# A decoder layer on eight cores: the last projection's bias written to its banks by ScalarE, the second half's attention projection moved ahead of group 0's last one, VectorE's tail in another order

## The chip, the cores and the metric

The kernel runs on all 8 cores of one Trainium2 chip, each core with its own sixteen sequences and a copy of the weights. A time is the device time in microseconds of the slowest core, for one execution.

## What is computed

A post-norm decoder layer over x of 128 sequences, 64 positions and 128 channels (16 sequences on each core):

```python
x = layernorm(x + mamba(x))                  # selective scan: 256 inner channels, 16 states
x = layernorm(x + cross_attention(x, ctx))   # 16 heads of 8 channels, mask, Wo, bo
h = ((x @ weight) @ aux_weight1) @ aux_weight2
x = layernorm(x + tanh(h + bias))            # the last projection
```

The change lies wholly in the last two lines, and in the projection Wo of the line ahead of them. The three weights of the last projection are multiplied into one matrix, `w_ffn`, early in the kernel.

## The kernel before

A core's sequences are two groups (g 0 and 1) of 8 sequences, 512 rows each: 4 tiles of 128 rows by 128 channels. Some 150 us go to the scan, 32 steps of it, in which group 0's attention is interleaved. What is left behind the scan is group 0's second layer norm and last projection, and for group 1 everything from the scan's output on. Group 1 is worked there in parts: part a is tiles 0 and 1, part b tiles 2 and 3.

Each engine has its own program, in the order in which the source issues it. TensorE's is a table, `WORK`: for each step a list of jobs (name, group, PSUM bank). The last entry, step 33, is the tail. Its jobs that matter here: `atra`/`atrb` transpose the attention output of a part, `woa`/`wob` multiply it by Wo, `x2tr` transposes the normalised rows that go into the last projection (group 0 whole, then `x2tra`, `x2trb`), and `ffn`, `ffna`, `ffnb` are the last projections. Before a job writes a bank it waits until the job that had the bank last has been read (`claim`, `released`). A job ends with an increment of `work_ready`, so readers wait for its place in the table.

ScalarE copies each transposed block from PSUM to SBUF (`copy`, `copy_rows`), and takes the tanh. VectorE adds the residual (`add_residual`, line 1079), takes mean and variance (`statistics`, lines 1052 to 1064, which ends with `var_eps`), and normalises group 1 (`normalise`, line 1071). GpSimd takes the root, a power of -0.5 (`deviation`, line 1334), and normalises group 0's x2.

The bias comes in two ways. For group 0, VectorE adds it when it reads the bank (`add_ffn_bias`, line 1084) and writes the sum to SBUF, where ScalarE's tanh (line 815) works in place. For group 1, TensorE lays it into the banks ahead of the projection: at the job `x2tra` it first issues two matmuls on zeros that only keep it busy (`KEEP_WARM`, line 435), then two matmuls of a row of ones with a row of the bias (`begin_rows`, line 461), and `ffna` and `ffnb` add to these.

VectorE's tail is written out by hand. `statistics` takes a function `between`, called after the statistics of the tiles and before they are aggregated. With it, the normalisation of part a stands between the statistics and the aggregation of part b, in the second layer norm (normalisation into `b_rep`) and in the third (into `ctx_in`, which goes to the output). The sum of group 0's x2 and its tanh (line 1251) stands behind part b's `var_eps`, then part b is normalised, and the third layer norm's statistics of group 0 (w 2) and of group 1 (w 3) follow. The outputs are stored in three pieces: group 0, part a, part b.

Of the kernel before, what the change touches and what calls it, by code (L numbers as in the profile page):

```python
# [6 lines left out]
def decoder_layer(nc, t, out_dram):  # L7
# [4 lines left out]
    B, S, D = t["x"].shape  # L12
    P = 128
# [43 lines left out]
    def copies(pair):  # L57
# [41 lines left out]
             ("atrb", 1, 7), ("ffn", 0, 5), ("wob", 1, 4), ("x2tra", 1, 2), ("ffna", 1, 0), ("x2trb", 1, 6), ("ffnb", 1, 1)],  # L99
# [14 lines left out]
    def tiles_in(part):  # L114
# [4 lines left out]
    KEEP_WARM = {("raw0", 0): ("raw0", 0, 2), ("pv1", 0): ("pv1", 0, 2), ("pv2", 0): ("pv2", 0, 2), ("pv3", 0): ("pv3", 0, 4),  # L119
                 ("x2tra", 1): ("x2tra", 1, 2)}  # L120

    BEGUN = {("pt6", 0): ((1, "outpa"), (1, "outpb")), ("x2tra", 1): ((1, "ffna"), (1, "ffnb"))}
# [19 lines left out]
    with ctx:  # L142
# [12 lines left out]
        ones = sb("ones", [1, P])  # L155
# [99 lines left out]
        hb_ready, x1_biased, x2_ready, f_ready = sem("hb_ready"), sem("x1_biased"), sem("x2_ready"), sem("f_ready")  # L255
        f_summed = sem("f_summed")
# [174 lines left out]
        def _(pe):  # L431
# [24 lines left out]
            def begin_rows(name, g):  # L456

                part = name[-1] if name[-1] in PARTS else ""
                bank = claim(name, g)
                if name.startswith("ffn"):  # L460
                    mm(bank[:, rows_in(part)], ones[:, :], ffn_rep[0:1, :].unsqueeze(1).to_broadcast([1, len(PARTS[part]), D]),
                       start=True, stop=False, skip_group_check=True)
                else:
                    rows_of(bank, x_in[:, g, :, :], part, True)
                    released(pe, "y0", g)
                    projected(bank, g, 0, part)
# [13 lines left out]
            def work(name, g):  # L480
# [3 lines left out]
                if (name, g) in KEEP_WARM:  # L484
                    *place, count = KEEP_WARM[name, g]
                    spare = claim(*place)
                    for _ in range(count):
                        warm_up(spare)
                for later, begun in BEGUN.get((name, g), ()):
                    begin_rows(begun, later)  # L490
# [162 lines left out]
                if kind == "ffn":  # L653
                    if g == 0:
                        released(pe, "ffw", 0)
                    released(pe, "x2tr" + part, g)
                    rows_times(bank, x2T, w_ffn[:, :], part, g == 0)
# [53 lines left out]
        def _(act):  # L711
# [98 lines left out]

            def tanh_ffn(g, part=""):
                tiles = tiles_in(part)
                if g == 0:
                    released(act, "ffn", 0)
                    A(f[:, :, :], f[:, :, :], ACT.Tanh).then_inc(f_ready, 1)
# [113 lines left out]
            copy_rows("atr", 1, "a", attT)  # L929
            copy("x2tr", 0, x2T[:, :])  # L930
            copy_rows("atr", 1, "b", attT)
            tanh_ffn(0)
            copy_rows("x2tr", 1, "a", x2T)
# [9 lines left out]
        def _(dve):  # L943
# [139 lines left out]
            def add_ffn_bias():  # L1083
                read_out(V.tensor_tensor(f[:, :, :], rows("ffn", 0), ffn_rep[:, :].unsqueeze(1).to_broadcast([P, NP, D]), ALU.add),
                         "ffn", 0)

# [85 lines left out]
            const(V.memset(ones[:, :], 1.0))  # L1172
# [85 lines left out]
            statistics(3, f1, "b", lambda: normalise(3, f1, o[:, 1, :, :], o_ready["a"], "a"))  # L1258
# [111 lines left out]
DVE_WARM, DVE_ONES, DVE_SPREAD, DVE_VEC, DVE_SKIP, DVE_ZERO, DVE_A, DVE_CONSTS = 1, 5, 8, 12, 14, 16, 17, 18  # L1370
# [31 lines left out]
```

## Time and profile before

| what | us |
|---|---|
| median of the 2 runs shown (192.72 and 193.8) | 193.26 |
| the profiled execution | 193.83 |
| its span, on the slowest core (core 3) | 192.3 |
| spans of the eight cores | 187.8 to 192.3 |
| VectorE busy, over the span | 158.0 (82%) |
| TensorE busy | 154.3 (80%) |
| GpSimd busy | 134.1 (70%) |
| ScalarE busy | 104.7 (54%) |

The span is the stretch from the first to the last instruction of one core; the time of an execution has some launch and end around it, 1.5 us here. The busy shares are means over stages with different limits and say little of the tail, which is the last 20 us. In the trace a float32 matmul of 128 columns appears as two records (x8 is four matmuls), and the names of a tile are cut at a digit, so `x` in the trace can be `x1` or `x2`, and `ps` is all of PSUM.

### The profile page before, as it was taken

To read this page: it belongs to the slowest core of one execution; us is meant where nothing else is said; L and a number is where in the kernel's file an instruction comes from. 1 tells how busy PE (TensorE), PEld (TensorE's weight loads), DVE (VectorE), ACT (ScalarE), POOL (GpSimd) and SP (SyncE) were. 2 spreads that over 40 slices of the span, in tenths; PEclk is the share of its full clock that TensorE was granted. 3 is DMA by queue.
4 is the path that set the end of the run, shared out by engine and by line. 5 is a ranking of instruction groups with operands and counts; after the bars stand their busy time and mean duration, and the time that the engine had idled before them with its cause. 6 is when DMAs were issued, how large, how long until landed. Compare 5 with 4: busy or idle time off the path is not lost.

```text
span 192.3 us, 3278 instructions; the slowest of 8 cores (187.8 to 192.3 us)
## 1 busy us (share of the span) xinstructions
PE 154.3 (80%) x836; PEld 67.9 (35%) x836; DVE 158.0 (82%) x257; ACT 104.7 (54%) x169; POOL 134.1 (70%) x80
## 2 busy tenths in 40 slices
PE   6998999998559299677918995999976799999720
PEld 2535443322003114033602232243741543688410
DVE  6197479899899999899699999999988659934673
ACT  2674365755388856875626668194760113952250
POOL 7764045479999999999799999999964237001231
PEclk9986788888867658676775787688888858886975
DMA  4810389969861078811699100000110000000003
GB/s 93 226 27 14 111 160 205 254 166 201 186 187 39 2 146 219 284 37 23 179 231 205 50 2 0 0 3 5 22 28 4 0 2 0 3 3 0 0 0 113
DMA packets 15872, 16.49 MB, mean 86 GB/s; under 512 B 4839, under 2 KB 9646, under 8 KB 15854
## 3 DMA queue, kind: packets, MB, share of 16 engines
q1 hardware_dynamic: 15572, 16.26, 34.6%
q8 instruction: 7, 0.11, 0.2%
q14 instruction: 11, 0.09, 0.2%
q10 hardware_dynamic: 282, 0.02, 0.1%
HBM read 6.71 MB, written 0.66 MB: 38 GB/s over the span
## 4 chain that ended last, share of the span: by engine, by line
PE 30%; POOL 24%; issue 17%; DVE 14%; DMA 6%; ACT 3%; SPq 3%; DVEq 1%; POOLq 0%; ACTq 0%
POOL dbu L1297 14%; POOL st L1305 7%; PE ps L621 4%; DVE st L1028 4%; PE ps L628 3%; SPq L321 3%; PE ps L639 3%; DMA dt_rep<-dt 3%; PE ps L686 3%; DMA u_rep<-u 3%; PE ps L435 3%; PE ps L476 2%; PE ps L612 2%; PE ps L470 2%; PE ps L448 2%
## 5 line engine op out<-in xcount | busy, mean ns | idle before, releaser
L1028 DVE TENSOR_TENSOR_SCAN st<-ps,dbu 128x512 f32<-128x512 f32 x64 | 74.7, 1207 | 4.1 <-POOL dbu L1297 1.8
L1297 POOL TENSOR_TENSOR dbu<-u_rep,b_rep 128x1024 f32<-128x1024 f32 x30 | 70.2, 2360 | 4.8 <-DMA u_rep<-u 4.8
L737 ACT ACTIVATE ps<-dt_rep,a_rep 128x504 f32<-128x504 f32 x60 | 40.4, 684 | 22.9 <-DVE st L1028 22.4
L686 PE MATMUL ps<-st,ysel 128*32 128x512 f32 (+1 forms) x130 | 33.3, 788 | 8.5 <-POOL st L1305 7.5
L1305 POOL TENSOR_TENSOR st<-st,c_rep 128x1024 f32<-128x1024 f32 x14 | 33.0, 2355 | 1.7 <-DVE st L1028 1.6
L1334 POOL TENSOR_TENSOR rstd<-var_eps,minus_half 128x2 f32<-128x2 f32 (+1 forms) x9 | 7.8, 861 | 33.1 <-DVE var_eps L1064 33.1
L1036 DVE TENSOR_TENSOR st<-st,ps 128x1024 f32<-128x1024 f32 x17 | 20.3, 1193 | 0.0
L686 PEld LDWEIGHTS ps<-st,ysel 128*32 128x32 f32 x130 | 4.5, 119 | 29.1 <-issue 28.8
L1101 DVE TENSOR_REDUCE nmax<-ps 128x16 f32<-128x1024 f32 (+1 forms) x9 | 9.8, 1090 | 1.8 <-PE ps L621 1.8
L621 PE MATMUL ps<-k_bd,qT 64*64 64x512 f32 x64 | 10.7, 746 | 0.0
L1340 POOL TENSOR_TENSOR dbu<-dbu,b_rep 128x512 f32<-128x512 f32 x2 | 2.5, 1266 | 10.4 <-ACT dbu L725 10.4
L435 PE MATMUL ps<-warm 128*128 128x512 bf16 x20 | 7.7, 519 | 2.1 <-DVE warm L1168 1.5
L550 PE MATMUL ps<-h,w_x 128*96 128x512 f32 x8 | 5.6, 796 | 4.4 <-DVE h L989 3.9
L746 ACT ACTIVATE ps<-c_rep 128x512 f32<-128x512 f32 x14 | 8.3, 591 | 1.7 <-DVE st L1036 1.7
L533 PE MATMUL ps<-xTp,w_conv 128*128 128x512 f32 x16 | 9.0, 713 | 0.0
L725 ACT ACTIVATE prT<-ps 128x512 f32<-128x512 f32 x8 | 4.6, 597 | 7.8 <-PE ps L628 7.8
L669 PE MATMUL ps<-h,skip 128*128 128x512 f32 x8 | 5.8, 821 | 3.6 <-DVE yg L1044 3.6
L448 PE MATMUL ps<-ident,x 128*128 128x128 f32 x12 | 3.2, 406 | 4.3 <-DVE x L1071 4.3
L980 DVE SCALAR_TENSOR_TENSOR prT<-ps,vec,prT 128x488 f32<-128x488 f32 (+2 forms) x6 | 4.3, 732 | 2.7 <-ACT prT L755 2.3
L470 PEld LDWEIGHTS ps<-w_out,yg 128*128 128x128 f32 x32 | 5.5, 248 | 2.4 <-issue 2.3
L612 PE MATMUL ps<-maskneg,identb 128*128 128x512 bf16 x16 | 6.3, 485 | 0.0
L470 PE MATMUL ps<-w_out,yg 128*128 128x128 f32 x32 | 5.6, 332 | 0.7 <-DVE yg L1044 0.7
(168 smaller groups left out, 270.1 us busy)
## 6 DMA issues: line engine op xcount, KB each, us to landing
dt_rep<-dt SPq DMA_DIRECT2D x16, 256.0 KB, 4.6
u_rep<-u SPq DMA_DIRECT2D x16, 256.0 KB, 5.0
c_rep<-bc_rows SPq DMA_DIRECT2D x8, 256.0 KB, 4.1
b_rep<-bc_rows SPq DMA_DIRECT2D x7, 256.0 KB, 3.6
x_in<-in_x_dram SPq DMA_DIRECT2D x2, 256.0 KB, 5.4
w_conv<-in_L_attn_conv_w_dram SPq DMA_DIRECT2D x1, 512.0 KB
ctx_in<-in_ctx_dram SPq DMA_DIRECT2D x2, 256.0 KB, 3.5
k_bd<-kT SPq DMA_DIRECT2D x32, 16.0 KB
```

The lines of the kernel that those rows point to most:

```text
L435: mm(bank, warm[:, :], warm[:, :].unsqueeze(1).to_broadcast([P, NP, P]), start=True, stop=True)
L470: last = mm(bank[:, i * D:(i + 1) * D], yg[:, c, i * P:(i + 1) * P], w_out[:, c, :], start=False, stop=c == NH2 - 1, skip_group_check=True)
L533: last = mm(bank, w_conv[:, tap, c * P:(c + 1) * P], xTp[:, g, :, tap:tap + S], start=False, stop=tap == KC - 1)
L612: mm(banks[half], identb[:, :], maskneg[:, :].unsqueeze(1).to_broadcast([P, HP, S]), start=True, stop=False, skip_group_check=True)
L621: last = mm(banks[half][b * S:(b + 1) * S, :], qT[heads, (2 * c + b) * S:(2 * c + b + 1) * S], k_bd[heads, 2 * c + b, :, :], start=False, ...
L686: last = mm(ps[j * C32:(j + 1) * C32, Y_BANK, cols], ysel[:, :], st[:, states(s), c * R + cols.start:c * R + cols.stop], start=False, stop ...
L737: A(da[:, c, :].rearrange("p (b s) -> p b s", b=NB)[:, :, 1:], src.rearrange("p (b s) -> p b s", b=NB)[:, :, 1:], ACT.Exp, scale=a_rep[:, ...
L1028: V.tensor_tensor_scan(st[:, states(s), c * R:(c + 1) * R], da[:, c, :], dbu[:, s % NDB, c * R:(c + 1) * R], 0.0, ALU.mult, ALU.add).then_ ...
L1036: V.tensor_tensor(both, both, ps[:, C_BANK, :].unsqueeze(1).to_broadcast([P, 2, R]), ALU.mult).then_inc(cs_ready, 1)
L1101: V.tensor_reduce(top, src, AX.X, ALU.max, negate=True).then_inc(max_ready, 1)
L1297: Q.tensor_tensor(dbu[:, s % NDB, :].rearrange("p (c r) -> p c r", c=2), u_rep[:, first:first + 2, :], b_rep[:, q, :].unsqueeze(1).to_broa ...
L1305: Q.tensor_tensor(both, both, c_rep[:, q, :].unsqueeze(1).to_broadcast([P, 2, R]), ALU.mult).then_inc(cs_pool, 1)
```

## The change

The bias now lies in the banks of all three projections before they start, and ScalarE writes it there: a copy of `ffn_rep`, the bias on all partitions, to the bank (`seed_bias`). Ahead of that TensorE multiplies zeros into each of these banks (`CLEAR`), and the seed waits for it: 512 columns for group 0's bank ahead of `woa`, 256 columns each for the banks of `ffna` and `ffnb` ahead of `atrb`. The projections wait for the seed and add to it. VectorE's bias add for group 0 goes, and ScalarE's tanh reads the bank itself. The two warming matmuls and the two matmuls with the row of ones go, and so does the row of ones. In the table, `atrb` moves ahead of `x2tr`, and `wob` ahead of `ffn`. ScalarE copies in that order. VectorE no longer normalises part a between statistics and aggregation of part b, but behind them, in both layer norms; the sum with group 0's tanh waits for the bank's release in place of the old semaphore.

```diff
-             ("pv2", 1, 0), ("atra", 1, 1), ("pv3", 1, 2), ("woa", 1, 3), ("x2tr", 0, 6),
-             ("atrb", 1, 7), ("ffn", 0, 5), ("wob", 1, 4), ("x2tra", 1, 2), ("ffna", 1, 0), ("x2trb", 1, 6), ("ffnb", 1, 1)],
+             ("pv2", 1, 0), ("atra", 1, 1), ("pv3", 1, 2), ("woa", 1, 3),
+             ("atrb", 1, 7), ("x2tr", 0, 6), ("wob", 1, 4), ("ffn", 0, 5), ("x2tra", 1, 2), ("ffna", 1, 0), ("x2trb", 1, 6), ("ffnb", 1, 1)],
...
-                 ("x2tra", 1): ("x2tra", 1, 2)}
...
-    BEGUN = {("pt6", 0): ((1, "outpa"), (1, "outpb")), ("x2tra", 1): ((1, "ffna"), (1, "ffnb"))}
+    BEGUN = {("pt6", 0): ((1, "outpa"), (1, "outpb"))}
+    CLEAR = {("woa", 1): (("ffn", 0),), ("atrb", 1): (("ffna", 1), ("ffnb", 1))}
+    CLEARED = [job for jobs in CLEAR.values() for job in jobs]
...
-        ones = sb("ones", [1, P])
...
-                if name.startswith("ffn"):
-                    mm(bank[:, rows_in(part)], ones[:, :], ffn_rep[0:1, :].unsqueeze(1).to_broadcast([1, len(PARTS[part]), D]),
-                       start=True, stop=False, skip_group_check=True)
...
+                for later, gg in CLEAR.get((name, g), ()):
+                    cleared_part = later.removeprefix("ffn")
+                    mm(claim(later, gg)[:, rows_in(cleared_part)], warm[:, :],
+                       warm[:, :].unsqueeze(1).to_broadcast([P, len(PARTS[cleared_part]), P]),
+                       start=True, stop=True, skip_group_check=True).then_inc(cleared, 1)
...
                     released(pe, "x2tr" + part, g)
-                    rows_times(bank, x2T, w_ffn[:, :], part, g == 0)
+                    pe.wait_ge(bias_seeded["ffn" + part], 1)
+                    rows_times(bank, x2T, w_ffn[:, :], part, False)
...
+            def seed_bias(name, g):
+
+                act.wait_ge(cleared, 1 + CLEARED.index((name, g)))
+                tiles = tiles_in(name.removeprefix("ffn"))
+                A(ps[:, bank_of(name, g), :].rearrange("p (i d) -> p i d", i=NP)[:, tiles, :],
+                  ffn_rep[:, :].unsqueeze(1).to_broadcast([P, tiles.stop - tiles.start, D]), ACT.Copy).then_inc(bias_seeded[name], 1)
...
                 if g == 0:
-                    released(act, "ffn", 0)
-                    A(f[:, :, :], f[:, :, :], ACT.Tanh).then_inc(f_ready, 1)
+                    ins = A(f[:, :, :], held("ffn", 0).rearrange("p (i d) -> p i d", i=NP), ACT.Tanh)
+                    read_out(ins, "ffn", 0)
...
             copy_rows("atr", 1, "a", attT)
+            seed_bias("ffn", 0)
+            copy_rows("atr", 1, "b", attT)
             copy("x2tr", 0, x2T[:, :])
-            copy_rows("atr", 1, "b", attT)
+            seed_bias("ffna", 1)
             tanh_ffn(0)
+            seed_bias("ffnb", 1)
...
-            def add_ffn_bias():
-                read_out(V.tensor_tensor(f[:, :, :], rows("ffn", 0), ffn_rep[:, :].unsqueeze(1).to_broadcast([P, NP, D]), ALU.add),
-                         "ffn", 0)
...
             statistics(1, x1[:, 1, :, :], "a")
-            add_ffn_bias()
             add_residual(1, "b")
-            statistics(1, x1[:, 1, :, :], "b", lambda: normalise(1, x1[:, 1, :, :], x2_last, x2_ready, "a"))
-            dve.wait_ge(f_ready, 1)
+            statistics(1, x1[:, 1, :, :], "b")
+            normalise(1, x1[:, 1, :, :], x2_last, x2_ready, "a")
+            released(dve, "ffn", 0)
             V.tensor_tensor(f[:, :, :], x2[:, :, :], f[:, :, :], ALU.add).then_inc(f_summed, 1)
...
-            statistics(3, f1, "b", lambda: normalise(3, f1, o[:, 1, :, :], o_ready["a"], "a"))
+            statistics(3, f1, "b")
+            normalise(3, f1, o[:, 1, :, :], o_ready["a"], "a")
             normalise(3, f1, o[:, 1, :, :], o_ready["b"], "b")
```

TensorE's tail before, from `woa` on (`attT` is the transposed attention output, `x2` the rows of group 0, `b_rep` those of group 1):

```order
L476 MATMUL ps<-wT,attT 128x128 x2
L448 MATMUL ps<-ident,x2 128x128 x4
L448 MATMUL ps<-ident,att 128x128 x2
L476 MATMUL ps<-w_ffn,x2T 128x128 x4
L476 MATMUL ps<-wT,attT 128x128 x2
L435 MATMUL ps<-warm 128x512 x2
L461 MATMUL ps<-ffn_rep,ones 128x256 x2
L448 MATMUL ps<-ident,b_rep 128x128 x2
```

The same place after the change (`warm` is a block of zeros, L488 the clearing matmuls):

```order
L488 MATMUL ps<-warm 128x512
L473 MATMUL ps<-wT,attT 128x128 x2
L488 MATMUL ps<-warm 128x256 x2
L449 MATMUL ps<-ident,att 128x128 x2
L449 MATMUL ps<-ident,x2 128x128 x4
L473 MATMUL ps<-wT,attT 128x128 x2
L473 MATMUL ps<-w_ffn,x2T 128x128 x4
L449 MATMUL ps<-ident,b_rep 128x128 x2
```

The second `wT,attT` (`wob`) stands one place ahead of `w_ffn,x2T` (`ffn`), where it stood one place behind, and three clearing matmuls take the place of the four that stood ahead of `b_rep`.

ScalarE's tail before, from the copy of part a's attention output on:

```order
L822 ACTIVATE attT<-ps 128x256
L725 ACTIVATE x2T<-ps 128x512
L822 ACTIVATE attT<-ps 128x256
L815 ACTIVATE f<-f 128x512
L822 ACTIVATE x2T<-ps 128x256
```

And after (L818 are the seeds):

```order
L832 ACTIVATE attT<-ps 128x256
L818 ACTIVATE ps<-ffn_rep 128x512
L832 ACTIVATE attT<-ps 128x256
L728 ACTIVATE x2T<-ps 128x512
L818 ACTIVATE ps<-ffn_rep 128x256
L824 ACTIVATE f<-ps 128x512
L818 ACTIVATE ps<-ffn_rep 128x256
L832 ACTIVATE x2T<-ps 128x256
```

The copy of part b's attention output changes places with that of group 0's rows, and the seeds stand ahead of both, ahead of the tanh and behind it.

VectorE's tail before, from the end of part a's statistics on:

```order
L1064 TENSOR_SCALAR var_eps<-mv 128x2
L1084 TENSOR_TENSOR f<-ps,ffn_rep 128x512
L1079 TENSOR_TENSOR x1<-ps,x1 128x256
L1052 BN_STATS stats<-x1 128x6 x2
L1071 TENSOR_SCALAR b_rep<-x1,mv,rstd 128x128 x2
L1060 MEMSET unused 128x4
L1062 BN_AGGR mv<-stats 128x2 x2
L1064 TENSOR_SCALAR var_eps<-mv 128x2
L1251 TENSOR_TENSOR f<-x2,f 128x512
L1071 TENSOR_SCALAR b_rep<-x1,mv,rstd 128x128 x2
```

And after:

```order
L1077 TENSOR_SCALAR var_eps<-mv 128x2
L1092 TENSOR_TENSOR x1<-ps,x1 128x256
L1065 BN_STATS stats<-x1 128x6 x2
L1073 MEMSET unused 128x4
L1075 BN_AGGR mv<-stats 128x2 x2
L1077 TENSOR_SCALAR var_eps<-mv 128x2
L1084 TENSOR_SCALAR b_rep<-x1,mv,rstd 128x128 x2
L1259 TENSOR_TENSOR f<-x2,f 128x512
L1084 TENSOR_SCALAR b_rep<-x1,mv,rstd 128x128 x2
```

The bias add is gone, and the first normalisation moved from between statistics and aggregation to behind `var_eps`. The third layer norm's normalisation of part a moves in the same way.

## Rows read from the trace of the kernel before

**Rows 1.** chain that ended last, in order of time: start us, us, what

```profile
175.87 0.61 ACT x2T L725
...
176.61 2.21 PE ps L476 x12
...
179.07 0.43 DVE x L1079
...
189.49 0.35 DVE ctx_in L1071
```

**Rows 2.** timeline, core 3, 174 to 180: start, us, engine line op out<-in xcount

```profile
174.06 0.85 PE L476 MATMUL ps<-wT,attT 128*128 128x128 f32 x4
...
174.71 1.06 PE L448 MATMUL ps<-ident,x 128*128 128x128 f32 x4
...
175.56 0.63 PE L448 MATMUL ps<-ident,att 128*128 128x128 f32 x2
...
176.36 0.38 ACT L822 ACTIVATE attT<-ps 128x256 f32<-128x256 f32 x1
...
176.61 1.75 PE L476 MATMUL ps<-w_ffn,x2T 128*128 128x128 f32 x8 [0.41 <-ACT x2T L725]
...
178.19 0.61 PE L476 MATMUL ps<-wT,attT 128*128 128x128 f32 x4
178.46 0.69 DVE L1084 TENSOR_TENSOR f<-ps,ffn_rep 128x512 f32<-128x512 f32 x1 [1.77 <-PE ps L476]
...
178.63 0.59 PE L435 MATMUL ps<-warm 128*128 128x512 bf16 x2
...
179.24 0.63 ACT L815 ACTIVATE f<-f 128x512 f32<-128x512 f32 x1 [2.51 <-DVE f L1084]
```

**Rows 3.** windows, 175 to 176: PE, PEld, DVE, ACT, POOL busy, granted clock, DMA, GB/s

```profile
175.00:176.00 1.00, 1.00 (x6) 0.79 (x4) 0.88 (x3) 0.14 (x1) 0.00 (x0) 0.50 0.00 0
```

**Rows 4.** timeline, core 3, 179.5 to 185, VectorE, GpSimd, ScalarE

```profile
179.59 0.48 DVE L1052 BATCH_NORM_STATS2 stats<-x 128x6 f32<-128x128 f32 x2
...
180.85 0.17 DVE L1064 TENSOR_SCALAR var_eps<-mv 128x2 f32<-128x2 f32 x1
180.95 0.69 DVE L1251 TENSOR_TENSOR f<-x,f 128x512 f32<-128x512 f32 x1
181.16 1.04 POOL L1334 TENSOR_TENSOR rstd<-var_eps,minus_half 128x2 f32<-128x2 f32 x1 [3.60 <-DVE var_eps L1064]
...
182.31 0.60 DVE L1071 TENSOR_SCALAR b_rep<-x,mv,rstd 128x128 f32<-128x128 f32 x2 [0.66 <-POOL rstd L1334]
182.54 0.38 ACT L818 ACTIVATE x<-ps 128x256 f32<-128x256 f32 x1 [0.92 <-PE ps L476]
...
184.41 0.43 DVE L1120 TENSOR_TENSOR x<-b_rep,x 128x256 f32<-128x256 f32 x1
```

**Rows 5.** timeline, core 3, 186 to 190, VectorE and GpSimd

```profile
186.41 0.42 DVE L1120 TENSOR_TENSOR x<-b_rep,x 128x256 f32<-128x256 f32 x1
186.62 0.77 POOL L1334 TENSOR_TENSOR rstd<-var_eps,minus_half 128x2 f32<-128x2 f32 x1 [0.91 <-DVE var_eps L1064]
186.94 0.48 DVE L1052 BATCH_NORM_STATS2 stats<-x 128x6 f32<-128x128 f32 x2
187.49 0.60 DVE L1071 TENSOR_SCALAR ctx_in<-x,mv,rstd 128x128 f32<-128x128 f32 x2
...
188.02 0.17 DVE L1062 BATCH_NORM_AGGREGATE mv<-stats 128x2 f32<-128x6 f32 x1
...
188.68 0.70 POOL L1334 TENSOR_TENSOR rstd<-var_eps,minus_half 128x2 f32<-128x2 f32 x1 [1.30 <-DVE var_eps L1064]
```

**Rows 6.** part 5 of the page: ScalarE's copy from SBUF to PSUM

```profile
L746 ACT ACTIVATE ps<-c_rep 128x512 f32<-128x512 f32 x14 | 8.3, 591 | 1.7 <-DVE st L1036 1.7
```

**Rows 7.** timeline, core 1: woa and normalisation b

```profile
171.23 0.82 PE L476 MATMUL ps<-wT,attT 128*128 128x128 f32 x4
...
178.50 0.60 DVE L1071 TENSOR_SCALAR b_rep<-x,mv,rstd 128x128 f32<-128x128 f32 x2 [0.66 <-POOL rstd L1334]
```

More of the change, by code:

```diff
@@ L117, in decoder_layer @@
     END = max(WORK) + 1
-    KEEP_WARM = {("raw0", 0): ("raw0", 0, 2), ("pv1", 0): ("pv1", 0, 2), ("pv2", 0): ("pv2", 0, 2), ("pv3", 0): ("pv3", 0, 4),
-                 ("x2tra", 1): ("x2tra", 1, 2)}
-    BEGUN = {("pt6", 0): ((1, "outpa"), (1, "outpb")), ("x2tra", 1): ((1, "ffna"), (1, "ffnb"))}
+    KEEP_WARM = {("raw0", 0): ("raw0", 0, 2), ("pv1", 0): ("pv1", 0, 2), ("pv2", 0): ("pv2", 0, 2), ("pv3", 0): ("pv3", 0, 4)}
+    BEGUN = {("pt6", 0): ((1, "outpa"), (1, "outpb"))}
+    CLEAR = {("woa", 1): (("ffn", 0),), ("atrb", 1): (("ffna", 1), ("ffnb", 1))}
+    CLEARED = [job for jobs in CLEAR.values() for job in jobs]
     JOBS = [(name, g, (bank, bank + 1) if name[:2] == "sc" else (bank,)) for s in sorted(WORK) for name, g, bank in WORK[s]]
@@ L254, in decoder_layer @@
         acc_ready, tapped, h_ready, c_early = sem("acc_ready"), sem("tapped"), sem("h_ready"), sem("c_early")
-        hb_ready, x1_biased, x2_ready, f_ready = sem("hb_ready"), sem("x1_biased"), sem("x2_ready"), sem("f_ready")
-        f_summed = sem("f_summed")
+        hb_ready, x1_biased, x2_ready = sem("hb_ready"), sem("x1_biased"), sem("x2_ready")
+        cleared = sem("ffn_banks_cleared")
+        f_summed, bias_seeded = sem("f_summed"), {name: sem(f"{name}_seeded") for name in ("ffn", "ffna", "ffnb")}
         less_half, shift_ready, y_gated = sem("less_half"), sem("shift_ready"), sem("y_gated")
@@ L459, in begin_rows @@
                 bank = claim(name, g)
-                if name.startswith("ffn"):
-                    mm(bank[:, rows_in(part)], ones[:, :], ffn_rep[0:1, :].unsqueeze(1).to_broadcast([1, len(PARTS[part]), D]),
-                       start=True, stop=False, skip_group_check=True)
[L463 to L466, printed above, removed]
+                rows_of(bank, x_in[:, g, :, :], part, True)
+                released(pe, "y0", g)
+                projected(bank, g, 0, part)
             def projected(bank, g, c, part):
@@ L1171, in _ @@
             const(V.memset(one_half[:, :], 0.5))
-            const(V.memset(ones[:, :], 1.0))
             assert count["consts"] == DVE_ONES
@@ L1369 @@
 ACT_CONSTS = 2
-DVE_WARM, DVE_ONES, DVE_SPREAD, DVE_VEC, DVE_SKIP, DVE_ZERO, DVE_A, DVE_CONSTS = 1, 5, 8, 12, 14, 16, 17, 18
+DVE_WARM, DVE_ONES, DVE_SPREAD, DVE_VEC, DVE_SKIP, DVE_ZERO, DVE_A, DVE_CONSTS = 1, 4, 7, 11, 13, 15, 16, 17
 WARMING = 8
```

## The prediction

> **What bounds the kernel now.** I read the page of the slowest core (core 3) first, then the chain of waits for its last 20 us, then the timeline of those microseconds by engine, then the granted clock and two other cores for the same place. All but one memset of the change lies after 172 us of a 192.3 us span, so the long scan stage ahead of it (VectorE and GpSimd take turns there) is out of the question. In the chain [rows 1] the reader is to see four links: ScalarE's copy of group 0's transposed rows, then 2.21 us of TensorE without a break, then VectorE's add of the second half's attention projection at 179.07, and from there VectorE and GpSimd alternating to the end. The timeline [rows 2] shows why TensorE is in it: it runs in order, and the last projection of group 0 (176.61, 1.75 us) stands ahead of the second half's attention projection (178.19, 0.61 us). The input of the latter, ScalarE's copy at 176.36 of 0.38 us, was there at 176.74, so that projection waits 1.45 us for work that nothing needs yet. What follows the add is a chain of sums: statistics, GpSimd's root, normalisation [rows 4, 5], 10.4 us from 179.07 to 189.49.
>
> The profiled execution took 193.83 us, of which 192.3 are the span; the median of the runs shown is 193.26. I work out a difference and take it from the median. 2% of it is 3.9 us, about what a measurement of this kernel can tell from no change.
>
> **TensorE's new order.** I follow core 3 from its projection woa at 174.06 [rows 2], which now has the first clearing matmul (512 columns) ahead of it. Two matmuls of that size took 0.59, so one costs 0.3 at most, and at half the clock twice that; I take 0.25. The clock was granted at 0.50, that is 1.2 of 2.4 GHz, from about 175 on [rows 3]. Woa then issues from 174.31 to 174.96 (0.65, as before from 174.06 to 174.71). VectorE's first residual add moves by 0.25 and costs nothing: statistics and a root behind it were over long before the second add, and still are. The two clearing matmuls of 256 columns come next: 0.45 at that clock, to 175.41. They hide in part: the two transposes behind them need VectorE's last division, which allows them at about 175.1. Those transposes: the four of x2tr took 0.85 from start to next start, so two take 0.43, to 175.84, and their result stands 0.63 after their start, at 176.04. ScalarE answers 0.1 later (the transposes' end at 175.77, then 175.87 in rows 1) and copies for 0.38, to 176.52; TensorE could answer 0.14 later, at 176.66. But now x2tr stands between: 0.85, to 176.69. So the second projection starts at 176.7 where it started at 178.19, and VectorE's add follows its start by 0.88 as before, or by 1.2 if it too runs at half; I take 1.1: 177.8 against 179.07, **a gain of 1.25**. Bounds: with every matmul at half, clears of 0.45 twice, woa 1.0, transposes 0.43 and 0.85, projection 1.0 and 0.27 of answer, the add comes 4.4 after woa's old start, at 178.5, a gain of 0.6; with everything at the full clock it comes 2.95 after, at 177.0, a gain of 2.1.
>
> **ScalarE's three seeds.** Each is a copy out of SBUF into PSUM. The row for that kind of copy of 512 columns says 0.591 [rows 6]; the two of 256 columns I put at 0.38, like the copy at 176.36. The first runs from about 174.5 to 175.1, while ScalarE idled until 175.87, so it is hidden. The second falls between the x2T copy and the tanh, while TensorE multiplies; the third, behind the tanh, is done well before the next transposes, unless tanh is late, and then it delays x2T by up to 0.4. That lands on VectorE's add of part a, which waits at all only if its tanh comes over 1 us later. Price 0, and 0.4 without cover. What goes: VectorE's bias add of 0.69 (178.46), which was between the two residual adds but finished at 179.15 against a projection that came at the same time; it frees nothing by itself. The two warming matmuls and the two bias-row matmuls go from TensorE (178.63 on), off the chain. The memset of ones on one partition goes at the start, beside TensorE's first warming matmuls: 0, and without that cover a gain of about 0.17, as the smallest instructions of VectorE take (180.85 in rows 4).
>
> **Group 0's last projection is late now.** x2tr's result stands at 176.9, x2T is copied from 177.0 to 177.6, and the projection may start at 177.75; the other one has issued its matmuls by then. Its reader started 1.85 after its start (176.61 to 178.46). ScalarE's tanh, which now reads PSUM itself, starts at 179.6 and takes 0.63 (179.24): 180.23. VectorE's sum f follows at 180.3.
>
> **VectorE behind the add.** Counted from the add (T, 179.07 before): statistics end at 1.00 (179.59 and 0.48); without the normalisation in between, their aggregation starts after a wait for VectorE's own semaphore, 0.11 where an add and its statistics have one (186.83 to 186.94 in rows 5). That is 0.3 earlier than behind a normalisation of 0.60, so var_eps moves from 1.78 to 1.5 [rows 4], and normalisation a comes behind it, from 1.6 to 2.2. In new times that is 180.0. The sum f stands next, in front of normalisation b: it waits for the tanh to 180.3, ends at 181.0, and normalisation b starts there or 0.2 later: GpSimd's root for it, started at T+1.8 = 179.6, needs 0.70 to 1.04. Before, b started at 182.31. So of the 1.25 about **1.2 arrive here** (bounds: 0.6 with a tanh 0.6 later, 2.5 at the full clock). What now queues behind the new wait is all of VectorE's rest. Part a's transposes come some 0.7 later against T, but the tanh behind them ended at 182.92 and VectorE's add took it up at 184.41 [rows 4]: that slack of 1.5 covers it. From normalisation b to the last statistics all is as before.
>
> **The last reorder.** Before, normalisation a (187.49) of 0.60 stood ahead of aggregation and of the root that ends the chain [rows 5]. Now aggregation starts 0.11 after the statistics (187.42 to 187.53, before 188.02): **0.49 earlier**, at most. Part a's store starts 0.5 later, but is still issued a microsecond ahead of b's. Against it stands one thing: GpSimd's root of 0.70 now runs beside normalisation a. How such a pair behaves: beside VectorE's adds with two SBUF inputs the root took 0.77 and 1.04, and both times it ended 0.56 after the add did (186.83 to 187.39, 181.64 to 182.20) [rows 4, 5]; alone it took 0.70. By that pattern, normalisation a from about 187.96 to 188.56 would hold the root until 189.12 in place of 188.89, where it ended at 189.38 before, and 0.26 of the gain stays. Whether normalisation, with one SBUF input, holds it at all no row shows. I take 0.35, the middle.
>
> The Trainium skill (SBUF — State Buffer, Who interferes with whom) says that VectorE in a two-port mode, which a tensor_scalar may enter, or with two SBUF inputs, and GpSimd lock each other out of a shared port pair for a whole instruction. By that rule the last reorder gives 0.26 and no more, and the sum f would also stand still while the first root runs.
>
> **The sum:** 1.2 + 0.35 = 1.55. 193.83 - 1.55 = 192.3 for an execution like the profiled one; from the median 193.26 - 1.55 = **191.7 us**.
>
> **Rivals.** (1) *VectorE and GpSimd block each other.* The root behind normalisation a ends at 180.0 + 0.56 = 180.6, the sum f may only then start, normalisation b starts at 181.2, gain 1.1; with luck the other way round, the second tile of a waits for the root (0.7) and a's transposes with it. The last reorder gives 0.2 or less. 193.26 - 1.2 = 192.1. For it: the 0.56 twice. Against: no row has this pair of operations. That is the rule named above. Chance 0.2.
> (2) *The clock stays full.* The clearing matmuls keep TensorE busy where it fell to half. Then T is 2.95 and, with the tanh done early, normalisation b 5.7 after 174.06, at 179.8: gain 2.5 + 0.35, 190.4. For it: core 1 had such a tail, with 7.27 from woa at 171.23 to normalisation b at 178.50, against 8.25 on core 3 [rows 7]. Against: the fall on core 3 came while TensorE was busy. Chance 0.12.
> (3) *Slower: the clock is at half through the whole tail.* The warming pair is gone, and VectorE now waits for the tanh of a projection that runs late. At half, from woa: add at 4.4, x2T copied at 4.1, projection 2.05 (core 3's 1.75 and the 0.3 by which its end ran faster, my estimate) and 0.2 until it is read, tanh from 6.4 to 7.0, sum to 7.7, normalisation b at 7.7. On a core that had 8.25 this still gains; on one that had 7.27 it loses 0.45, of which the last reorder gives back 0.2 to 0.35. So it decides where the slowest core had its full clock before and loses it now: 193.26 + 0.2 = 193.5. Against: the slowest core of the profile ran at half already. Chance 0.08.
> (4) *The change doesn't shorten the chain*, as the slowest core is held elsewhere (a store, the scan stage): 193.2, chance 0.03; nothing in the chain speaks for it.
>
> **How the numbers follow.** Forecast 191.7 with 0.57, its own range 191.1 to 192.4. The rivals reach from 190.4 to 193.5; leaving out the upper one and half of the fast one gives 190.5 to 193.1. Faster by over 2% needs under 189.4, beyond every case here: 0.03. Slower by over 2% needs 197.1: 0.01. Within: 0.96.
>
> **What would show it.** Right: the second half's projection starts about 2.6 us after woa, not 4.1; the add T about 1.3 earlier; the sum f waits for the tanh; the last root starts 0.49 earlier relative to its statistics. Wrong: normalisation b no earlier than 8 us after woa; a last root of over 1 us; seeds that TensorE waits for; a part a tanh for which VectorE waits.

## The result, and the profile after

The changed kernel took 191.31 us (median of 11, 187.11 to 192.94) against 193.05 (10, 192.0 to 193.8). The ratio of that comparison is 0.977 [0.969, 0.986]: 2.3% less time, with an interval that reaches from 1.4 to 3.1%, where 0.8% was forecast. Two more comparisons of the same two kernels gave 0.9934 [0.9907, 0.9960] and 0.9986 [0.9763, 1.0210]. In nearly every execution, of either kernel, some cores run the scan at a lower granted clock of TensorE than others, and which and how many they are changes from one execution to the next. Of the changed kernel's executions in the first comparison only two, 189.71 and 187.11, count as fast, and its ratio rests on them.

The cores of the profiled execution show that (191.49 us, span 189.9 on core 2):

```profile
core 2: 189.9 us, clock 0.754
...
core 7: 183.7 us, clock 0.899
```

Windows of cores 2 and 7 over the end of the scan (columns as in [rows 3]). The program is the same, the clock is not; core 7 is further on in it, so its 30 us hold other instructions (285 records of TensorE against 222):

```profile
140.00:170.00 30.00, 26.84 (x222) 14.61 (x222) 22.22 (x52) 12.22 (x21) 10.37 (x10) 0.78 0.02 4
```

```profile
140.00:170.00 30.00, 24.79 (x285) 15.30 (x281) 22.96 (x58) 12.68 (x23) 10.38 (x10) 1.00 0.01 2
```

So cores are compared with cores of the same clock below: under 0.82 in the mean (most of the scan below full speed) and above. The table pools all executions whose cores are on record (those of the kernel before in the first comparison are not); the letters are those of the experiments.

| kernel | executions | mean us | mean span, cores under 0.82 (count) | above (count) |
|---|---|---|---|---|
| before | 89 | 192.89 | 189.81 (514) | 184.93 (198) |
| changed | 34 | 191.36 | 188.18 (182) | 183.72 (90) |
| E2 TensorE's order alone | 14 | 193.22 | 190.38 (76) | 185.98 (36) |
| E3 VectorE's order alone | 14 | 193.10 | 189.63 (88) | 184.37 (24) |
| E4 seeds alone | 11 | 192.91 | 189.67 (62) | 185.72 (26) |
| E5a changed, second norm in the old order | 7 | 191.32 | 188.25 (44) | 184.43 (12) |
| E5b changed, last norm in the old order | 10 | 191.41 | 188.31 (46) | 184.04 (34) |
| E6 changed, four warming matmuls | 12 | 190.62 | 187.46 (54) | 184.32 (42) |
| E7 as E6, second norm in the old order | 8 | 190.38 | 187.76 (32) | 183.68 (32) |
| E8 changed, two warming matmuls | 13 | 190.67 | 187.73 (58) | 184.32 (46) |

The changed kernel gains 1.53 us in the mean time, 1.63 on the cores of lower clock and 1.21 on the others. The spans scatter by 0.9 to 1.6 within a class (standard deviation), and the two cores of a pair (0 and 1, 2 and 3, 4 and 5, 6 and 7) were always in the same class, so a few tenths between rows of few executions mean nothing.

The timeline of core 2 from woa on; it answers to [rows 2], and line 488 is the clearing matmul, line 818 a seed:

```profile
172.64 0.43 PE L488 MATMUL ps<-warm 128*128 128x512 bf16 x1
...
172.90 0.96 PE L473 MATMUL ps<-wT,attT 128*128 128x128 f32 x4
...
173.66 0.63 PE L488 MATMUL ps<-warm 128*128 128x256 bf16 x2
...
174.08 0.63 PE L449 MATMUL ps<-ident,att 128*128 128x128 f32 x2
...
174.51 1.06 PE L449 MATMUL ps<-ident,x 128*128 128x128 f32 x4
...
175.36 1.17 PE L473 MATMUL ps<-wT,attT 128*128 128x128 f32 x4
...
176.51 1.13 PE L473 MATMUL ps<-w_ffn,x2T 128*128 128x128 f32 x8
176.64 0.42 DVE L1092 TENSOR_TENSOR x<-ps,x 128x256 f32<-128x256 f32 x1 [1.00 <-PE ps L473]
...
177.74 0.60 ACT L824 ACTIVATE f<-ps 128x512 f32<-128x512 f32 x1 [1.20 <-PE ps L473]
```

The second projection issues 2.46 after woa (172.90 to 175.36), where [rows 2] had 4.13 (174.06 to 178.19). The add is 4.00 behind the first new instruction; before, it was 5.01 behind woa [rows 1, 2]. Group 0's tanh is over at 178.34.

The same core further on, against [rows 4]:

```profile
178.26 0.60 DVE L1084 TENSOR_SCALAR b_rep<-x,mv,rstd 128x128 f32<-128x128 f32 x2
178.46 0.69 POOL L1343 TENSOR_TENSOR rstd<-var_eps,minus_half 128x2 f32<-128x2 f32 x1 [1.95 <-DVE var_eps L1077]
178.77 0.68 DVE L1259 TENSOR_TENSOR f<-x,f 128x512 f32<-128x512 f32 x1
...
179.00 0.41 PE L449 MATMUL ps<-ident,b_rep 128*128 128x128 f32 x2 [1.36 <-DVE b_rep L1084]
179.38 0.60 DVE L1084 TENSOR_SCALAR b_rep<-x,mv,rstd 128x128 f32<-128x128 f32 x2
...
180.15 1.20 PE L473 MATMUL ps<-w_ffn,x2T 128*128 128x128 f32 x4 [0.73 <-ACT x2T L832]
...
181.44 0.38 ACT L828 ACTIVATE x<-ps 128x256 f32<-128x256 f32 x1 [1.54 <-PE ps L473]
...
181.93 0.43 DVE L1129 TENSOR_TENSOR x<-b_rep,x 128x256 f32<-128x256 f32 x1 [0.38 <-ACT x L828]
...
184.28 0.43 DVE L1129 TENSOR_TENSOR x<-b_rep,x 128x256 f32<-128x256 f32 x1 [0.68 <-ACT x L828]
...
185.89 0.60 DVE L1084 TENSOR_SCALAR ctx_in<-x,mv,rstd 128x128 f32<-128x128 f32 x2
186.10 0.70 POOL L1343 TENSOR_TENSOR rstd<-var_eps,minus_half 128x2 f32<-128x2 f32 x1 [1.66 <-DVE var_eps L1077]
186.90 0.60 DVE L1084 TENSOR_SCALAR ctx_in<-x,mv,rstd 128x128 f32<-128x128 f32 x2 [0.40 <-POOL rstd L1343]
```

Three things are to be seen. The root at 178.46 took 0.69 where it took 1.04 [rows 4], and the sum f beside it 0.68: neither held the other. VectorE waits 0.38 and then 0.68 for the tanh of parts a and b; in [rows 4, 5] it waited for neither. And the last root took 0.70 beside a normalisation.

The projection behind the first wait took 1.20, at the half clock (windows of core 2):

```profile
178.00:179.00 1.00, 0.00 (x0) 0.03 (x1) 0.89 (x5) 0.62 (x2) 0.54 (x1) 1.00 0.00 0
...
180.00:181.00 1.00, 0.85 (x4) 0.88 (x5) 0.86 (x7) 0.00 (x0) 0.00 (x0) 0.50 0.00 0
```

TensorE had idled 1.36 us up to 179.00; from about 180 it is granted 0.50. The idle time alone does not decide it: it was 1.20 to 1.36 on all 24 profiled cores of the changed kernel, and part a's projection took 1.19 to 1.20 on seven of them and 0.68 on the rest. Nor does the half clock alone make VectorE wait: before, cores 0 and 4 ran that projection in 1.20 and 1.19, and VectorE did not wait there. On core 7, with its full clock there, the same add waits for nothing:

```profile
174.69 0.68 PE L473 MATMUL ps<-w_ffn,x2T 128*128 128x128 f32 x4 [0.73 <-ACT x2T L832]
...
175.48 0.38 ACT L828 ACTIVATE x<-ps 128x256 f32<-128x256 f32 x1 [1.03 <-PE ps L473]
...
175.92 0.17 DVE L1077 TENSOR_SCALAR var_eps<-mv 128x4 f32<-128x4 f32 x1
176.03 0.42 DVE L1129 TENSOR_TENSOR x<-b_rep,x 128x256 f32<-128x256 f32 x1
```

Times counted from woa (in kernels with clearing matmuls from the first of these, which stands ahead of it), from the timelines of the cores of each profile:

| us behind woa | second residual add | normalisation b | last normalisation | end of the span |
|---|---|---|---|---|
| before, full clock in the tail | 3.83 | 7.07 | 14.25 | 17.0 to 17.1 |
| before, half clock (core 0) | 5.12 | 8.36 | 15.54 | 18.4 |
| changed, full clock | 2.87 | 5.61 | 12.3 to 12.5 | 15.3 to 15.4 |
| changed, half clock (core 2) | 4.00 | 6.74 | 14.26 | 17.26 |

The two rows at half clock are one core each, and such cores differ: core 6 before had 5.90, 9.15, 16.33 and 19.07. In the mean of all profiled cores under 0.82 the add moves from 4.69 to 3.41 and the end from 17.90 to 16.34 (10 and 12 cores); on the others the end moves from 17.04 to 15.33 (6 and 12 cores).

### The profile page after: what moved, and what is told of

It is laid out like the page before. It is cut to its first block, busy times and chain, and to the rows that moved or that the text cites. A ratio compares the mean times of both kernels' runs of the same rounds, so it can differ in the third digit from the quotient of the medians.

```text
span 189.9 us, 3278 instructions; the slowest of 8 cores (183.4 to 189.9 us)
## 1 busy us (share of the span) xinstructions
PE 152.9 (81%) x833; PEld 68.4 (36%) x833; DVE 157.7 (83%) x255; ACT 105.8 (56%) x172; POOL 133.7 (70%) x80
## 4 chain that ended last, share of the span: by engine, by line
PE 38%; POOL 22%; issue 18%; DVE 10%; ACT 5%; DMA 3%; SPq 1%; DVEq 0%; POOLq 0%; ACTq 0%
POOL dbu L1306 13%; POOL st L1314 7%; PE ps L623 4%; PE ps L630 4%; DVE st L1041 3%; PE ps L641 3%; PE ps L689 3%; PE ps L473 3%; DMA u_rep<-u 3%; PE ps L436 3%; PE ps L449 2%; PE ps L523 2%; PE ps L520 2%; PE ps L614 2%; PE ps L467 2%
## 5 line engine op out<-in xcount | busy, mean ns | idle before, releaser
L1343 POOL TENSOR_TENSOR rstd<-var_eps,minus_half 128x2 f32<-128x2 f32 (+1 forms) x9 | 7.3, 807 | 32.4 <-DVE var_eps L1077 32.4
L436 PE MATMUL ps<-warm 128*128 128x512 bf16 x18 | 6.8, 513 | 2.1 <-DVE warm L1177 1.5
```

The source lines that it names most:

```text
L436: mm(bank, warm[:, :], warm[:, :].unsqueeze(1).to_broadcast([P, NP, P]), start=True, stop=True)
```

## The experiments

**The two kernels again.** The kernel before was compared with itself, and the changed kernel with it twice more, to see what the first ratio is made of.

> The kernel before, unchanged, with the clock of every core in every execution. Theory A (the change shortens the tail alone, and the rest of the 2.3% is which clock the chip granted to the stages ahead of the tail): here too some executions have cores whose mean clock is about 0.88 to 0.90 and whose spans are 4 to 6 us shorter than those at 0.75 to 0.78, and at a like clock a span is 1.5 to 2.5 us longer than in the changed kernel. Tail from woa's start to the start of the last normalisation 14.4 to 16.4 us. Theory B (the change itself lets the clock stay at full ahead of the tail): no core above 0.80 in any execution of this kernel. Ratio 1.00 by both.

> The changed kernel on the same chip. Theory A: tail from the first clearing matmul to the start of the last normalisation 12.3 to 14.3 us, 2.1 shorter on the mean of the cores, so a ratio of 0.985 to 0.993 where the clocks of both kernels are alike. Theory B: ratio below 0.98 again, with cores at 0.88 to 0.90 in this kernel alone.

> The changed kernel once more, as the yardstick of this call. Theory A (the shorter chain of the tail is all of the gain, and the rest of the first ratio came from executions in which the first 172 us ran at a higher clock): ratio 0.990 to 0.994, as it had when it was run again (0.9934). Rival B (the change itself brings those executions): ratio near 0.977 again. In the tail, on cores at the half clock, VectorE waits 0.3 to 0.7 for each tanh of parts a and b; on cores at the full clock it waits for neither.

Measured: the kernel before against itself 0.9977 [0.9945, 1.0009], with six of its eight profiled cores at a clock of 0.88 to 0.90 and spans of 183.2 to 187.1; so the kernel before has such cores too. The changed kernel 0.9934 and 0.9986, as given above. In the third comparison the kernel before had one execution of 188.76 with all eight cores at 0.86 to 0.91; the changed kernel's 187.11 in the first comparison had all eight at 0.88 to 0.91. Like against like that is 1.65 us less, from one execution each. The share of cores above 0.82 goes with the comparison, not with the kernel: in the third it was 0.39 before and 0.38 changed. Theory B, that the change brings that clock, falls.

**E2, TensorE's order alone** (table and ScalarE's copies; seeds and VectorE as before):

```diff
-             ("pv2", 1, 0), ("atra", 1, 1), ("pv3", 1, 2), ("woa", 1, 3), ("x2tr", 0, 6),
-             ("atrb", 1, 7), ("ffn", 0, 5), ("wob", 1, 4), ("x2tra", 1, 2), ("ffna", 1, 0), ("x2trb", 1, 6), ("ffnb", 1, 1)],
+             ("pv2", 1, 0), ("atra", 1, 1), ("pv3", 1, 2), ("woa", 1, 3),
+             ("atrb", 1, 7), ("x2tr", 0, 6), ("wob", 1, 4), ("ffn", 0, 5), ("x2tra", 1, 2), ("ffna", 1, 0), ("x2trb", 1, 6), ("ffnb", 1, 1)],
...
+            copy_rows("atr", 1, "b", attT)
             copy("x2tr", 0, x2T[:, :])
-            copy_rows("atr", 1, "b", attT)
```

> Only the order of TensorE and ScalarE is changed (atrb ahead of x2tr, wob ahead of the last projection of group 0); the bias stays where it was. Theory A by its steps: the add of the bias on VectorE stands ahead of the second residual add, and its projection is later by the 0.6 us of wob, so the residual add waits for it although its own projection is there; the tail gets longer by 0.3 to 0.9 us, ratio 1.001 to 1.005. Rival: TensorE's order is what counts, VectorE's add of the bias is in nobody's way: tail 1.0 to 1.5 shorter, ratio 0.992 to 0.995.

Measured: 1.0024 [0.9980, 1.0067]; the second add 4.59 behind woa at full clock (before 3.83) and 5.4 to 5.8 on three cores at half, so later, not earlier. Core 4:

```profile
173.51 1.17 PE L476 MATMUL ps<-wT,attT 128*128 128x128 f32 x4
...
174.56 1.82 PE L476 MATMUL ps<-w_ffn,x2T 128*128 128x128 f32 x8
...
176.48 0.69 DVE L1084 TENSOR_TENSOR f<-ps,ffn_rep 128x512 f32<-128x512 f32 x1 [2.59 <-PE ps L476]
...
177.09 0.41 DVE L1079 TENSOR_TENSOR x<-ps,x 128x256 f32<-128x256 f32 x1
```

The projection is done at 174.7, but VectorE's bias add stands ahead of the residual add and waits 2.59 us for group 0's projection, which is now the later of the two. The order is worth something only with the bias add gone.

**E3, VectorE's order alone** (the two reorders and the sum f; TensorE, bias as before):

```diff
-statistics(1, x1[:, 1, :, :], "b", lambda: normalise(1, x1[:, 1, :, :], x2_last, x2_ready, "a"))
+statistics(1, x1[:, 1, :, :], "b")
+normalise(1, x1[:, 1, :, :], x2_last, x2_ready, "a")
...
-statistics(3, f1, "b", lambda: normalise(3, f1, o[:, 1, :, :], o_ready["a"], "a"))
+statistics(3, f1, "b")
+normalise(3, f1, o[:, 1, :, :], o_ready["a"], "a")
```

> Only VectorE's order is changed, in both layer norms (part a normalised behind part b's statistics and not between). Theory A: the last root starts 0.49 earlier and part b of the second layer norm is normalised 0.0 to 0.3 earlier, tail 0.3 to 0.8 shorter, ratio 0.996 to 0.998. Rival, VectorE and GpSimd block each other: the root beside normalisation a takes 0.93 or more and the sum of group 0 takes over 0.69, tail 0.0 to 0.3 shorter. Rival, part a late: the tanh of part a comes 0.6 later, and where TensorE's clock is at half VectorE waits for it.

Measured: 0.9989 [0.9943, 1.0035]. Normalisation b stands 6.55 behind woa at full clock, 0.52 earlier, with a root of 0.70; four of the eight cores then wait 0.3 to 0.5 for part a's tanh and 0.6 for part b's. Where the add came at full clock, the end stands at 16.1 to 16.2 without such waits and at 16.8 to 17.1 with them (before 17.0 to 17.1). So the order alone gains 0.9 where TensorE keeps its clock, and most of it goes back where it does not.

**E4, the seeds alone** (clearing matmuls, seeds and tanh from PSUM; both orders as before):

> The seeds alone: ScalarE writes the bias and TensorE clears the banks, the bias add, the warming pair and the bias rows are gone, but TensorE, ScalarE and VectorE keep the order of the kernel before. My theory: the seeds free nothing by themselves, since the second attention projection still stands behind group 0's last one and the three clearing matmuls come on top: from the first clearing matmul to the second residual add 0.2 to 0.6 us longer than 3.83 (full clock) or 5.1 (half), the end of the tail the same or up to 0.6 later, ratio 1.000 to 1.003. Rival: VectorE's bias add of 0.69 was in the way: the add 0.3 to 0.7 earlier.

Measured: 0.9955 [0.9886, 1.0023]; second add 3.90 at full clock (before 3.83; 0.2 to 0.6 later was expected), end 17.1 (17.0 to 17.1). Alone they move next to nothing.

**E5, the changed kernel with one of VectorE's two normalisations back in its old order** (E5a the second layer norm, E5b the last; the lines of E3 turned round, one pair in each).

> The changed kernel with part a of the second layer norm normalised between part b's statistics and their aggregation again, as before; the third layer norm as changed. My theory: where TensorE's clock is at half, VectorE's two waits for part a's and b's tanh (0.38 and 0.68) come from part a's late normalisation; here part a's transposes come 0.6 earlier against the second residual add and both waits are under 0.1. Part b is normalised 0.3 later after the add (3.0 to 3.25, for 2.74), so on half-clock cores the last normalisation starts 13.5 to 13.9 after the first clearing matmul in place of 14.26, on full-clock cores 12.5 to 12.8 in place of 12.3 to 12.5; the slowest core is one at half, so ratio 0.988 to 0.993 against before, 0.002 to 0.003 under the changed kernel. Rival: the waits come from the projection's half clock alone: they stay above 0.3 and the tail grows by 0.3 on all cores.

> The changed kernel with the third layer norm's order of before. My theory: the last root starts 0.49 later after its statistics, but part a's store goes out 0.5 earlier, so from the last normalisation's start to the end of the span 2.75 to 2.9 in place of 3.0 to 3.1: the last reorder is worth 0.2 to 0.3 and not 0.35 or 0.49; the root takes 0.70 with and without a normalisation beside it. Rival, VectorE and GpSimd block each other: the root is 0.2 faster here, and the reorder is worth under 0.1.

Measured: E5a 0.9858 [0.9605, 1.0111], E5b 0.9815 [0.9726, 0.9904]. E5a: normalisation b 6.13 at full clock and 7.17 at half (5.61 and 6.74 with the new order), no wait for tanh on any core, and the sum f again starts ahead of the root. At full clock the end comes at 15.9, half a microsecond behind the changed kernel; on core 4, the one at half clock, it comes at 16.9, 0.4 ahead of the changed kernel's core 2. TensorE idled only 0.52 to 0.57 ahead of part a's transposes, and part a's projection took 0.68 on all eight cores, so this run does not tell the earlier transposes from the clock. Core 4:

```profile
176.62 0.69 DVE L1258 TENSOR_TENSOR f<-x,f 128x512 f32<-128x512 f32 x1
176.78 1.08 POOL L1342 TENSOR_TENSOR rstd<-var_eps,minus_half 128x2 f32<-128x2 f32 x1 [2.24 <-DVE var_eps L1077]
```

These are the pair of 178.77 and 178.46 in the changed kernel, with the sum first: the root is held until 0.55 after the sum's end. E5b: last root 0.70 here as there; the last normalisation starts 12.92 behind woa at full clock, against 12.3 to 12.5, but the span ends 2.75 to 2.85 behind it, against 2.8 to 3.1. So the last reorder brings the normalisation forward by 0.45 to 0.6 and loses about 0.15 of it before the end (means of 2.79 and 2.95; the end at 15.7 against 15.3 to 15.4). Part a's store is issued closer to part b's there; that this is the cause was only argued.

**E6 and E8, the changed kernel with warming matmuls back at part a's transposes** (four in E6, two in E8):

```diff
-KEEP_WARM = {("raw0", 0): ("raw0", 0, 2), ..., ("pv3", 0): ("pv3", 0, 4)}
+KEEP_WARM = {("raw0", 0): ("raw0", 0, 2), ..., ("pv3", 0): ("pv3", 0, 4),
+             ("x2tra", 1): ("x2tra", 1, 4)}
```

> The changed kernel with four matmuls of 512 columns on zeros ahead of part a's transposes, where TensorE has nothing to do for 1.3 us. Theory: the half clock under the projections of part a and b (1.20 in place of 0.68) is what VectorE waits for, and work in that gap raises the clock: projections 0.68 on more cores, waits for the tanh 0, last normalisation 0.5 to 1.0 earlier on cores that were at half. Rival: which cores are at half is set ahead of the tail (the mean clock of 0.755 says so), four matmuls change nothing: projections 1.20 and waits of 0.38 and 0.68 on about as many cores as before, and up to 0.4 lost where the transposes now queue behind the four.

> The changed kernel with four warming matmuls of 512 columns ahead of part a's last transposes, a second time. Theory A (the half clock of the projections of parts a and b is what makes VectorE wait for tanh): no wait for tanh on any core, both projections at 0.68 and not 1.20, from woa's clearing matmul to the last normalisation 12.3 to 12.7 on all cores or 13.4 on one or two, to the end 15.3 to 15.6 or 16.3; 0.3 to 0.5 us shorter than the changed kernel in the mean over the cores, so a ratio 0.002 to 0.004 below the changed kernel's. Rival (the first run had few half-clock cores by luck): projections at 1.20 and waits of 0.3 to 0.7 on some cores, as in the changed kernel, and the same ratio.

> Two warming matmuls in place of four, as many as the kernel before had there. Theory A (TensorE's idle 1.4 us ahead of part a's transposes is what lets the clock stay low): two fill 0.4 to 0.9 us of the idle time, so part of the cores keep the full clock; projections of 0.68 on more cores than in the changed kernel, fewer than with four; waits for tanh on one to four cores. Rival (the clock of the tail is set by something else, as the other cores): as many half-clock cores as the changed kernel.

Measured: E6 0.9825 [0.9557, 1.0092] the first time, and no ratio on record the second; E8 1.0036 [0.9930, 1.0142], against only two executions of the kernel before, the one of 188.76 named above and one of 191.30. The mean times of the third comparison: before 192.50 (23), changed 191.40 (14), E6 190.47 (6), E8 190.67 (13). Core 3 of E6's second profile, a core that lost its clock at woa as core 2 above did:

```profile
177.18 1.03 PE L437 MATMUL ps<-warm 128*128 128x512 bf16 x4
...
179.85 0.68 PE L474 MATMUL ps<-w_ffn,x2T 128*128 128x128 f32 x4 [0.73 <-ACT x2T L833]
...
181.18 0.43 DVE L1130 TENSOR_TENSOR x<-b_rep,x 128x256 f32<-128x256 f32 x1
```

```profile
175.00:176.00 1.00, 1.00 (x6) 0.93 (x4) 0.24 (x3) 0.63 (x2) 0.51 (x1) 0.50 0.00 0
...
178.00:179.00 1.00, 0.50 (x3) 0.21 (x2) 1.00 (x4) 0.32 (x2) 0.70 (x1) 1.00 0.00 0
...
180.00:181.00 1.00, 0.75 (x6) 0.51 (x6) 0.83 (x8) 0.37 (x2) 0.00 (x0) 1.00 0.00 0
```

The clock stays at 1.00 to 182, part a's projection takes 0.68 and the add waits for nothing; the last normalisation comes 13.45 behind woa, where core 2 of the changed kernel had 14.26, and the end 16.47 against 17.26. Over all profiles VectorE waits for both tanhs on 7 of 24 cores of the changed kernel and on none of 32 of E6 to E8. All seven are among its twelve under 0.82; E6 to E8 have 18 such cores, so the rival that the clock ahead of the tail decides it alone falls. Two matmuls do what four do; that they would keep fewer cores at full clock was wrong. E6 to E8 are faster than both kernels: 33 executions of mean 190.6, against 191.4 and 192.9. Part of that is how the clock fell: 0.45 of their cores stand above 0.82, against 0.33 and 0.28. Like with like, the tail of the profiled cores under 0.82 ends at 15.67 in the mean (14 cores of E6 and E8), where the changed kernel's ends at 16.34; on the others both end at 15.3.

**E7, as E6 with the second layer norm in its old order:**

> As before it, and in the second half's second normalisation part a is normalised between the statistics and the aggregation of part b, as in the kernel before. Theory A (the early aggregation gains on its own, as the root then runs beside normalisation a): with the waits gone, the old order costs its 0.3 and the blocked root another 0.2 to 0.3: last normalisation 12.8 to 12.9 at full clock, 13.3 to 13.9 at half, so 0.4 to 0.5 us behind the kernel with warming matmuls alone. Rival (the old order is as good, because part a's transposes then start earlier and take over the path): no difference to the kernel with warming matmuls alone.

Measured: last normalisation at 12.85 to 12.97 on five cores and up to 13.18, 0.4 to 0.5 behind E6 at full clock, as Theory A had it. The mean time is 190.38, against E6's 190.47 beside it: half a microsecond of the tail isn't visible in so few executions.

## Why the prediction was right or wrong

The median of the first comparison fell by 1.74 (193.05 to 191.31), the mean of all executions by 1.53; 1.55 was forecast. That these agree so well is partly luck: several terms of the sum are off, in both directions. What missed outright is the ratio, a gain over 2% to which the forecast gave a chance of 0.03.

**What made the ratio: missed.** The step that failed is the first one, that what lies ahead of 172 us is out of the question: the scan was put at nothing, and the gain over 2% at 0.03 because no case of the tail reached it. Instruction by instruction the scan is the same. But a core's span moves by 4 to 5 us with the clock of its scan (189.81 and 184.93 in the table), three times what the change is worth, and the slowest of eight cores with such scatter is not one profiled execution shifted by a constant. The profiled execution before had the lower clock on all eight cores; the two on which 0.977 rests had it on four (189.71) and on none (187.11). A ratio of few executions can so come out at 0.977 or at 0.999, and that the first one passed 2% is luck of the draw, as far as the record shows: the clocks of the kernel before are not on record for that comparison. The effect of the change itself is the shift of 1.2 to 1.6 within one class.

**TensorE's order: right, gain a little smaller.** The clearing matmul cost 0.26 (0.25 forecast), the two smaller ones 0.42 (0.45), x2tr 0.85 (0.85), but woa 0.76 (0.65). The add followed its projection by 1.28 where 1.1 was taken. Gain at the add: 1.12 at half clock (5.12 to 4.00), 0.96 at full; 1.25 was forecast.

**Seeds at no cost, and a bias add that frees nothing: right for each alone** (E4), but the sum never said that the order needs the bias add gone. E2 shows what it is worth there: 2.59 us of waiting on a core at half clock, and an add 0.8 later than before at full clock.

**Sum f waits for a late tanh: wrong.** The forecast gave group 0's projection 1.85 to its reader, since core 3 ran it at half clock. On core 2 the clock was back by then: the projection stood 1.23 ahead of the tanh (176.51 to 177.74), which ended 1.70 behind the add and not 2.4. The sum started 2.13 behind it, straight after normalisation a.

**Root and VectorE block each other: wrong, both times.** 1.2 was to arrive at normalisation b; 1.62 did at half clock (8.36 to 6.74), 1.46 at full. The rest comes from the sum that does not wait and a root that is not held (0.69 beside the sum, 0.70 beside normalisation a). The Trainium skill (SBUF — State Buffer, Who interferes with whom) has a VectorE instruction with two SBUF inputs contend with a GpSimd instruction that reads SBUF; of the lock it says that whoever issues first has the shared ports for the whole instruction and the other blocks. The traces agree for a root that comes second: 1.04 and 1.08 behind the sum in [rows 4] and E5a. They disagree where the root came first: neither the sum at 178.77 (0.68) nor the add at 181.93 (0.43, a root had started at 181.69) was held. Rival 1, built on that, falls.

**"That slack of 1.5 covers it": wrong at half clock.** The slack lay between part a's tanh (182.92) and VectorE's add (184.41) [rows 4]. Normalisation a went back against the add (by 0.7, as the forecast had it) and normalisation b forward (by 0.5), so both took from it; core 7 has 0.2 left (tanh over at 175.86, `var_eps` at 176.09), and a projection of 1.20 for 0.68 takes it below nothing: the waits of 0.38 and 0.68. From normalisation b to the last one it takes 7.5 on core 2, where it took 7.2 before and 6.8 was forecast; at full clock it takes 6.7 to 6.9. The sum put the two warming matmuls down as work off the chain that may go. E6 and E8 show what they did: with them the waits are gone.

**The last reorder: right in sum, by two misses.** 0.35 was forecast and 0.3 to 0.4 measured at full clock (E5b). But all of the normalisation's advance stays, since the root is not held (it starts 1.29 behind the start of its statistics, 184.81 to 186.10, where it started 1.74 behind in [rows 5]), and the end behind it, put at no cost, takes about 0.15 back. On the half-clock cores about 0.1 is left (17.3 in E5b, 17.2 in the changed kernel).

Added up on the cores at half clock, 1.12 at the add, 0.5 up to normalisation b, 0.34 lost up to the last one and about 0.15 behind it make 1.15 (18.41 to 17.26, one core against one); at full clock 1.7. The forecast's 1.55 lies between them.

**The other rivals.** That the clock stays full (rival 2) held on cores that were not the slowest of their profiles: the add at 2.87 and normalisation b at 5.61, where that rival had 2.95 and 5.7. Rival 3's mechanism, the missing warming pair and a tail at half clock, is what the half-clock cores show, with the waits at the tanh of parts a and b and not at that of group 0; it took back 0.8 of the gain on core 2 against E6's core 3, and did not turn the sign. Rival 4 is answered by the table: the spans of both classes became shorter, though which core is the slowest is set by the clock of its scan.

## What to carry to other kernels

An instruction that only keeps an engine busy can be worth more than it costs, through the clock of what comes after it (E6, E8): before removing it, look at who reads the next results, and how much slack is left once the rest of the change has used its share. Moving work forward on one engine pays only if nothing on the reader's engine still stands in the old order (E2). And where cores differ by more than the change is worth, compare cores of the same granted clock over many executions before believing a ratio in either direction.

## What the runs showed of the hardware

The hold between VectorE's sums of two SBUF inputs and GpSimd's root of two columns goes by which starts first. In all profiles together VectorE started first 146 times, by 0.04 to 0.21: the root, then 0.77 to 1.21 long, ended 0.54 to 0.57 behind VectorE's instruction. The root started first 78 times, by 0.04 to 0.54: it took 0.69 or 0.70, and the sum and the add their own 0.68 to 0.69 and 0.42 to 0.43. In the changed kernel a normalisation of two tiles (one SBUF input and two scalars for each row) that started 0.21 ahead of the root did not hold it (0.70).

The lower clock of the scan takes pairs of cores, not a whole die. In all 212 executions whose cores are on record, the cores 0 and 1, 2 and 3, 4 and 5, 6 and 7 stood on the same side of 0.82, and on 164 of their 424 dies one pair stood below and the other above. What picks the pairs no run tells. Windows of cores 5 and 7, which are of one die, in the changed kernel:

```profile
165.00:168.00 3.00, 3.00 (x64) 2.76 (x62) 2.18 (x5) 2.76 (x7) 0.00 (x0) 0.81 0.00 0
```

```profile
165.00:168.00 3.00, 3.00 (x68) 2.64 (x67) 1.10 (x4) 2.21 (x5) 0.00 (x0) 1.00 0.02 5
```

There cores 4 and 5 stand at 0.81, 6 and 7 at 1.00. The Trainium skill (TensorE: Matmul & The Clock Gate, Seeing it yourself) tells of a current limit that takes a whole die to 13/16 of the clock, 0.81; the value agrees with this row, its reach does not.

One thing stays open. In E3 VectorE stood still for 0.31 us ahead of the last normalisation of part a on all eight cores, and the last root took 0.80 there, which the changed kernel with the same order does not show. Core 5:

```profile
187.23 0.17 DVE L1064 TENSOR_SCALAR var_eps<-mv 128x2 f32<-128x2 f32 x1
187.54 0.80 POOL L1336 TENSOR_TENSOR rstd<-var_eps,minus_half 128x2 f32<-128x2 f32 x1 [1.55 <-DVE var_eps L1064]
187.70 1.35 DVE L1071 TENSOR_SCALAR ctx_in<-x,mv,rstd 128x128 f32<-128x128 f32 x4 [0.31 <-issue]
```

No run tells what it was.
